# Attention of a language-model block: both heads' q and k split at once and placed by transfers, and ScalarE rounding every step below the diagonal

## The chip, the cores and the metric

The kernel runs on one core of one Trainium2 chip. The metric is the device time of one execution in microseconds; lower is better. The engines are TensorE (PE in the profile, PEld its weight loads), VectorE (DVE), ScalarE (ACT), GpSimd (POOL) and SyncE (SP), which here only issues transfers.

## The reference, cut to what matters

The whole program is a token mixer of four layers, one causal attention and a routed feed-forward, over 2 sequences of 2048 tokens. The change touches the attention alone:

```python
latent_kv = x @ w_kv_down                    # [2, 2048, 128]
k, v = split(latent_kv @ w_kv_up)            # 16 heads of 64
q = x @ w_q
att = einsum('bqhd,bkhd->bhqk', q, k) * 64 ** -0.5
att = softmax(where(causal, att, -inf))
y = einsum('bhqk,bkhd->bqhd', att, v)
```

## The kernel before

**Precision.** The fast matmuls of the attention take rounded 32-bit operands (F32R). To keep the precision of full ones each operand is kept as a high part (rounded) and a low part (what the rounding left, rounded again). Head size is 64, half of the 128 partitions, so scores stack parts: `q_hl` holds q's high part in the own 64 partitions and its low part in the other 64, `k_hh` holds k's high part twice; one matmul of the two gives high x high + low x high. `q_hm` and `k_lo` add high x low, and in a spare row the subtraction of the row maximum. The probabilities e are split too (`e_hi`, `e_lo`), and so is v.

**Jobs and steps.** A job is one head of one sequence (batch); there are 32, numbered g, four to a round (a pair of heads times 2 batches), `hh` within it. The loop runs 7 rounds, the last stands unrolled behind it, and a job -1 in front only prepares. A job has 40 steps (`STEPS`, L881): query blocks qb of 512 columns times key chunks kc of 128, of which 16 lie on the diagonal (512, 384, 256 and 128 columns) and 24 below it (512 each): 17,408 columns. `BELOW` lists the latter.

**What a step does.** TensorE at step s issues the scores of step s + 4 (`LAG`) at L1339 and L1340 into one of 2 banks `ps_s`, then whatever `weave` (L1008) puts at s, then the values of step s at L1351, L1352, L1354 into `ps_o`. ScalarE takes the exponential of the scores (L1233). For two of three steps below the diagonal (`ACT_ROUNDS`) it takes it a second time, from the bank, with rounded output (L1237), and GpSimd makes `e_lo` (L1138, `POOL_SPLITS`); for the third, and on the diagonal, where it first masks (L1151), GpSimd rounds (L1155) and VectorE makes `e_lo` (L1318). The score bank is free after the last exponential that reads it (`scores_free`, L997). e, `e_hi` and `e_lo` have rings of 5.

**What is woven in.** During job g the next job's operands are made. If g is odd, the projections of the next batch's q and k come first, for both heads of the pair at once (64 + 64 partitions): four chunks of 512 tokens, q and k each, L1382 and L1385, into the single bank `ps_m`, drained by ScalarE into `q_raw` and `k_raw` (L1209, L1211). In every job one head is split: ScalarE writes its high parts into place (L1223 to L1225), VectorE the low parts (L1281, L1284), GpSimd the second copy of q's high part (L1168). Compute engines write the other 64 partitions directly. Even jobs also project v for the next batch (L1395), drained to `v_raw`, rounded by GpSimd (L1177), split by VectorE (L1289). Then 40 matmuls for the row maxima (`UNITS`, L1412) into 3 banks `ps_max`, read by VectorE (L1299 with a mask, L1303). They begin at step 3 of an odd job and step 1 of an even one, in the order of chunks.

**Order.** Every engine runs its own program in the order written; engines meet at semaphores alone. `Steps.done(unit)` is the count when all of a unit's increments are in. SyncE's program is this: per job, in the order of steps, a `turn` (L1076) behind each chunk's last maximum (the last at step 37), which writes 512 maxima to memory with one element a piece (L1082), waits for that and reads them back into a row of `q_hm` (L1086); and a `store` (L1068) of 64 rows and of the sums at the steps 3, 11, 23 and 39. In some jobs it first loads weights (L1062, L1063, L1066).

## Time and profile before

| | us |
|---|---|
| median of 3 runs (3438.25 to 3441.5) | 3439.38 |
| the profiled execution | 3431.96 |
| its span, first to last instruction | 3430.2 |

| engine | busy us | share of the span |
|---|---|---|
| TensorE | 3026.6 | 88% |
| VectorE | 2580.7 | 75% |
| GpSimd | 2145.3 | 63% |
| ScalarE | 1922.4 | 56% |

The token mixer and the latent projections run until about 950 us, the attention from there to 2945, the output projection and the routed part behind it. Matmuls are pipelined and their ends are modelled, so the spacing of their starts says more than the duration of one. PEclk is the granted TensorE clock as a share of full speed: 1.00 is 2.4 GHz, 0.50 is 1.2 GHz. In a view of waits each line names who waited for whom. Buffer numbers are left out of names.

### The profile page before, as it was taken

Reading aid. Unit: us, or ns where it says so; the run is one execution under the profiler, and the core shown is the slowest. Engines: PE = TensorE matmul, PEld = TensorE weight load, DVE = VectorE, ACT = ScalarE, POOL = GpSimd, SP = SyncE. Lnnn points to the kernel's source line nnn. Section 1 sums busy time; section 2 is a strip of 40 time slices with the busy share of each in tenths; the row PEclk is TensorE's granted clock in tenths of the full one; section 3 lists DMA queues with packets and bytes.
Section 4 is the critical chain, followed back from the end, with each engine's and each line's share of the span. In section 5 each row is a group of like instructions: output and inputs, shape, how many; then the busy total and the mean of one; then the engine's idle time right before and its main releaser. Section 6 shows DMA issues by size and latency. Waiting matters only on the chain. (4 is left out here: it accounts for less than half of the span.)

```text
span 3430.2 us, 57717 instructions
## 1 busy us (share of the span) xinstructions
PE 3026.6 (88%) x13750; PEld 2186.3 (64%) x13750; DVE 2580.7 (75%) x4834; ACT 1922.4 (56%) x3650; POOL 2145.3 (63%) x2647
## 2 busy tenths in 40 slices
PE   6999999999679989989999989989999999688297
PEld 4677677776446666666666666666666666466186
DVE  6888888887577777777778778778778778465654
ACT  4555555555346666666667666666666666300164
POOL 4565657555437777777777777777778778400154
PEclk9999999999889999999999999999999999799599
DMA  4000100000100000000000000000000000342144
GB/s 136 7 13 1 31 1 25 1 1 13 63 6 12 13 10 10 15 8 14 11 10 14 10 11 14 9 12 12 11 12 12 9 11 9 108 143 104 61 123 90
DMA packets 138666, 100.70 MB, mean 29 GB/s; under 512 B 83936, under 2 KB 115936, under 8 KB 138080
## 3 DMA queue, kind: packets, MB, share of 16 engines
q1 hardware_dynamic: 120160, 74.78, 8.1%
q0 software_dynamic: 7680, 12.72, 1.9%
q10 hardware_dynamic: 10496, 9.51, 0.8%
q14 instruction: 209, 1.71, 0.4%
q8 instruction: 121, 1.98, 0.3%
HBM read 62.76 MB, written 34.21 MB: 28 GB/s over the span
## 5 line engine op out<-in xcount | busy, mean ns | idle before, releaser
L1233 ACT ACTIVATE at_e<-at_ps_s 128x512 f32<-128x512 f32 (+3 forms) x1280 | 675.4, 531 | 495.3 <-PE at_ps_s L1340 454.1
L1138 POOL TENSOR_TENSOR at_e_lo<-at_e,at_e_hi 128x512 fp32r<-128x512 f32 x512 | 699.6, 1374 | 205.5 <-ACT at_e_hi L1237 144.0
L1318 DVE TENSOR_TENSOR at_e_lo<-at_e,at_e_hi 128x512 fp32r<-128x512 f32 (+3 forms) x768 | 519.2, 676 | 117.1 <-POOL at_e_hi L1155 114.6
L1303 DVE TENSOR_REDUCE at_part_max<-at_ps_max 128x1 f32<-128x512 f32 x768 | 516.6, 684 | 100.6 <-PE at_ps_max L1412 93.3
L1412 PE MATMUL at_ps_max<-at_k_hh,at_q_hl 128*128 128x512 f32 (+3 forms) x1280 | 501.4, 409 | 81.9 <-DVE at_part_max L1303 51.6
L1155 POOL TENSOR_SCALAR at_e_hi<-at_e 128x512 fp32r<-128x512 f32 (+3 forms) x768 | 481.6, 627 | 135.4 <-POOL at_e L1151 97.7
L1339 PE MATMUL at_ps_s<-at_q_hl,at_k_hh 128*128 128x512 f32 (+3 forms) x1280 | 480.3, 375 | 45.5 <-ACT at_e_hi L1237 22.1
L1354 PE MATMUL at_ps_o<-at_e_lo,at_v_hi 128*66 128x512 f32 (+3 forms) x1280 | 468.6, 366 | 22.3 <-POOL at_e_lo L1138 14.5
L1351 PE MATMUL at_ps_o<-at_e_hi,at_v_lo 128*66 128x512 f32 (+3 forms) x1280 | 476.0, 372 | 0.5 <-POOL at_e_hi L1155 0.5
L1340 PE MATMUL at_ps_s<-at_q_hm,at_k_lo 128*128 128x512 f32 (+3 forms) x1280 | 471.4, 368 | 0.0
L1352 PE MATMUL at_ps_o<-at_e_hi,at_v_hi 128*66 128x512 f32 (+3 forms) x1280 | 464.1, 363 | 0.0
L470 DVE SCALAR_TENSOR_TENSOR tm_u<-tm_xin,tm_conv_w,tm_u 128x512 f32<-128x512 f32 x384 | 392.3, 1041 | 62.1 <-ACT tm_xin L350 53.0
L1412 PEld LDWEIGHTS at_ps_max<-at_k_hh,at_q_hl 128*128 128x128 f32 x1280 | 243.5, 192 | 183.9 <-DVE at_part_max L1303 75.7
L1339 PEld LDWEIGHTS at_ps_s<-at_q_hl,at_k_hh 128*128 128x128 f32 x1280 | 244.1, 191 | 155.2 <-ACT at_e_hi L1237 36.8
L1299 DVE CUSTOM_DVE_ANT_0 at_ps_max<-at_ps_max,at_mask_qk 128x128 f32<-128x128 f32 (+3 forms) x512 | 251.8, 494 | 72.3 <-PE at_ps_max L1412 64.5
L1237 ACT ACTIVATE at_e_hi<-at_ps_s 128x512 fp32r<-128x512 f32 x512 | 304.4, 594 | 0.0
L1340 PEld LDWEIGHTS at_ps_s<-at_q_hm,at_k_lo 128*128 128x128 f32 x1280 | 244.3, 191 | 39.2
L1354 PEld LDWEIGHTS at_ps_o<-at_e_lo,at_v_hi 128*66 128x66 f32 x1280 | 176.4, 138 | 127.2 <-DVE at_e_lo L1318 18.5
L324 POOL TENSOR_TENSOR tm_u<-tm_u,tm_gate 128x512 f32<-128x512 f32 x128 | 174.0, 1392 | 129.0 <-DVE tm_u L536 129.0
L1352 PEld LDWEIGHTS at_ps_o<-at_e_hi,at_v_hi 128*66 128x66 f32 x1280 | 176.7, 138 | 93.8 <-issue 10.9
L1151 POOL TENSOR_SCALAR_AFFINE_SELECT at_e<-at_e 128x128 f32<-128x128 f32 x512 | 185.3, 362 | 81.1 <-ACT at_e L1233 35.8
L621 PE MATMUL tm_ring_a<-tm_x_hi,tm_w_in_hi 128*128 128x512 f32 x512 | 219.4, 428 | 11.5 <-issue 6.7
(241 smaller groups left out, 5778.2 us busy)
## 6 DMA issues: line engine op xcount, KB each, us to landing
attention_t<-at_o_sb SPq DMA_DIRECT2D x128, 128.0 KB
ro_o_slab<-attention_t SPq DMA_DIRECT2D x8, 2048.0 KB, 11.0
ex_w_up<-in_w_up SPq DMA_DIRECT2D x8, 768.0 KB, 4.1
ex_w_dn<-in_w_dn SPq DMA_DIRECT2D x8, 768.0 KB, 5.9
tm_done<-in_w_in SPq DMA_DIRECT2D x8, 512.0 KB, 4.9
h_mixed<-tm_done SPq DMA_DIRECT2D x8, 512.0 KB, 2.8
la_rows<-h_mixed SPq DMA_DIRECT2D x8, 512.0 KB, 4.6
ro_rows<-h_mixed SPq DMA_DIRECT2D x8, 512.0 KB, 5.2
```

The lines of the kernel that those rows point to most:

```text
L470: dve.scalar_tensor_tensor(out=acc, in0=xin[:, c, j:j + BLK], scalar=conv_w[:, l, c, j:j + 1], in1=acc, op0=ALU.mult, op1=ALU.add).then_in ...
L1138: pool.tensor_tensor(e_lo[sn % E_RING][:, off:], e[sn % E_RING][:, off:], e_hi[sn % E_RING][:, off:].bitcast(F32), ALU.subtract).then_inc( ...
L1155: pool.tensor_scalar(e_hi[sn % E_RING][:, off:], e[sn % E_RING][:, off:], 1.0, 1.0, ALU.mult, ALU.mult).then_inc(e_rounded_pool.sem, 1)
L1233: act.activation(e[sn % E_RING][:, off:], ps_s[sn % S_RING][:, off:], ACT.Exp, scale=SCALE).then_inc(e_ready.sem, 1)
L1303: dve.tensor_reduce(part_max[:, i, u:u + 1], ps_max[n % MAX_RING][:, 0:w], AX.X, ALU.max).then_inc(max_read.sem, 1)
L1318: dve.tensor_tensor(e_lo[sn % E_RING][:, off:], e[sn % E_RING][:, off:], e_hi[sn % E_RING][:, off:].bitcast(F32), ALU.subtract).then_inc(e ...
L1339: pe.matmul(out[:, off:], k_hh[h][:, keys], q_hl[h][:, queries], start=True, stop=False)
L1340: pe.matmul(out[:, off:], k_lo[h][:, keys], q_hm[h][:, queries], start=False, stop=True).then_inc(s_full.sem, 1)
L1351: pe.matmul(out[:, off:], v_lo[b][:, kc, h, :], e_hi[i][:, off:], start=(kc == 0), stop=False)
L1352: pe.matmul(out[:, off:], v_hi[b][:, kc, h, :], e_hi[i][:, off:], start=False, stop=False)
L1354: pe.matmul(out[:, off:], v_hi[b][:, kc, h, :], e_lo[i][:, off:], start=False, stop=(s in ENDS)).then_inc(pv_done.sem, 1)
L1412: pe.matmul(ps_max[n % MAX_RING][:, 0:w], q_hl[hn][:, i * P:(i + 1) * P], k_hh[hn][:, u * QB:u * QB + w], start=True, stop=True).then_inc( ...
```

## The change

- The split is made once for both heads, straight from the bank: ScalarE rounds a projection's chunk into `parts` (128 partitions, 4 kinds, 512 columns, two slots), VectorE subtracts it from the bank (`low`). `q_raw`, `k_raw` and the splits per head go.
- Transfers on SyncE's queue put the parts into the halves. In an odd job `place_first` places the first head with four transfers a chunk and copies the second head's 64 partitions to memory (`second`). In an even job `place_second` places all four chunks at step 0 from there, with 16 transfers.
- TensorE waits for `placed` before the first maximum of a chunk, and before scores. Maxima begin at step 6 of an odd job, step 2 of an even one.
- `ps_m` and the three `ps_max` become one ring of four banks, filled in the order of the weave.
- v is rounded by ScalarE from the bank into place and split by VectorE from the bank; `v_raw` goes.
- ScalarE rounds all 24 steps below the diagonal, by copying e from SBUF once its own exponential is done; the bank is free after the first exponential. GpSimd still makes `e_lo` of the same 16 steps a job, and masks and rounds the diagonal; it has no part in q or v any more.
- Turns, too, wait only until the scores of the job before are done.

```diff
-    S_RING, E_RING, O_RING, MAX_RING = 2, 5, 2, 3
+    S_RING, E_RING, O_RING, M_RING = 2, 5, 2, 4
     DIAGONAL = [kc >= KPQ * qb for qb, kc in STEPS]
     BELOW = [s for s in range(NS) if not DIAGONAL[s]]
-    ACT_ROUNDS = [s for n, s in enumerate(BELOW) if n % 3 != 2]
-    POOL_SPLITS = ACT_ROUNDS
+    ACT_ROUNDS = BELOW
+    POOL_SPLITS = [s for n, s in enumerate(BELOW) if n % 3 != 2]
...
+        parts = [sb(f"at_parts{i}", [P, 4, QB], F32R) for i in range(2)]
+        q_both = [sb(f"at_q_both{h}", [P, 2, T], F32R) for h in range(2)]
+        k_both = [sb(f"at_k_both{h}", [P, 2, T], F32R) for h in range(2)]
+        q_hl, q_hm = [t[:, 0, :] for t in q_both], [t[:, 1, :] for t in q_both]
+        k_hh, k_lo = [t[:, 0, :] for t in k_both], [t[:, 1, :] for t in k_both]
...
-        ps_m = psum("at_ps_m", [P, QB])
...
+            after = NP + NP // 2
             if hh % 2 == 1:
+
                 for n in range(NP):
                     at[n + n // 2].append(("proj", n, n // 2 + n % 2 * NQB))
-            first, after = 3 if hh % 2 == 1 else 1, NP + NP // 2
-            for c in range(NQB):
-                at[first - 1 + (3 if hh % 2 == 1 else 2) * c].append(("split", c, c))
+                    at[n + n // 2 + 1].append(("low", n, n // 2))
+                for c in range(NQB):
+                    at[3 * c + 2].append(("place", c, c))
+                ready = [3 * c + 6 for c in range(NQB)]
+            else:
+
+                at[0] += [("place", c, c) for c in range(NQB)]
+                ready = [2 + c for c in range(NQB)]
...
+            first, last = ready[0], NS - 2
             for n, (i, u) in enumerate(UNITS):
-                s = max(first + n * (last - first) // NU, first + 3 * (i // KPQ))
+                s = max(first + n * (last - first) // NU, ready[i // KPQ])
...
+            def place_first(g, hh, j, c):
+
+                t, cs = parts[c % 2][:].bitcast(F32), slice(c * QB, (c + 1) * QB)
+                own, other = slice(0, HD), slice(HD, P)
+                sp.wait_ge(s_full.sem, s_full.done(g - 1))
+                sp.sem_inc(placing_begun, 1)
+                sp.wait_ge(hi_ready.sem, hi_ready.done(j, 2 * c + 1))
+                sp.dma_start(q_both[0][own, :, cs].bitcast(F32),
+                             t[own, Q_HI:Q_HI + 1, :].broadcast_to([HD, 2, QB])).then_inc(placed[c].sem, 16)
+                sp.wait_ge(lo_ready.sem, lo_ready.done(j, 2 * c + 1))
+                sp.dma_start(q_both[0][other, 0, cs].bitcast(F32), t[own, Q_LO, :]).then_inc(placed[c].sem, 16)
+                sp.wait_ge(hi_ready.sem, hi_ready.done(j, 2 * c + 2))
+                sp.dma_start(k_both[0][other, 0, cs].bitcast(F32), t[own, K_HI, :]).then_inc(placed[c].sem, 16)
+                sp.wait_ge(lo_ready.sem, lo_ready.done(j, 2 * c + 2))
+                sp.dma_start(k_both[0][own, :, cs].bitcast(F32), t[own, K_HI:K_LO + 1, :]).then_inc(placed[c].sem, 16)
+                sp.wait_ge(placed[c].sem, placed[c].done(g))
+                sp.dma_start(second[c], t[other, :, :]).then_inc(kept[c].sem, 16)
+
+            def place_second(g, hh, j, c):
+                t, cs = second[c], slice(c * QB, (c + 1) * QB)
+                own, other = slice(HD, P), slice(0, HD)
+                sp.wait_ge(s_full.sem, s_full.done(g - 1))
+                sp.sem_inc(placing_begun, 1)
+                sp.wait_ge(kept[c].sem, kept[c].done(j))
+                sp.dma_start(q_both[1][own, :, cs].bitcast(F32),
+                             t[:, Q_HI:Q_HI + 1, :].broadcast_to([HD, 2, QB])).then_inc(placed[c].sem, 16)
+                sp.dma_start(q_both[1][other, 0, cs].bitcast(F32), t[:, Q_LO, :]).then_inc(placed[c].sem, 16)
+                sp.dma_start(k_both[1][other, 0, cs].bitcast(F32), t[:, K_HI, :]).then_inc(placed[c].sem, 16)
+                sp.dma_start(k_both[1][own, :, cs].bitcast(F32), t[:, K_HI:K_LO + 1, :]).then_inc(placed[c].sem, 16)
...
-                sp.wait_ge(pv_done.sem, pv_done.done(g - 1))
+                sp.wait_ge(s_full.sem, s_full.done(g - 1))
...
+                j = rnd * B + (hh + 1) // 2
                 for s in range(NS):
                     for what, n, c in todo[s]:
-                        if what == "max_end":
+                        if what == "place" and hh % 2 == 1:
+                            place_first(g, hh, j, c)
+                        elif what == "place":
+                            place_second(g, hh, j, c)
...
+                            c, kind = n // 2, (Q_HI, K_HI)[n % 2]
+
+                            if c < 2:
+                                act.wait_ge(placed[c + 2].sem, placed[c + 2].done(g - 1))
+                                act.wait_ge(kept[c + 2].sem, kept[c + 2].done(j - 1))
                             else:
-                                act.activation(k_raw[:, cs], ps_m[:], ACT.Copy).then_inc(proj_drained.sem, 1)
+                                act.wait_ge(placed[c - 2].sem, placed[c - 2].done(g + 1))
+                                act.wait_ge(kept[c - 2].sem, kept[c - 2].done(j))
+                            act.activation(parts[c % 2][:, kind, :], bank[:], ACT.Copy).then_inc(hi_ready.sem, 1)
                         elif what == "v":
 
-                            act.wait_ge(v_split.sem, v_split.done(jv, c - 1))
+                            act.wait_ge(pv_done.sem, pv_done.done(g - 1))
                             act.wait_ge(v_full.sem, v_full.done(jv, c + 1))
-                            act.activation(v_raw[c % 2][:], ps_m[:].rearrange("p (t h n) -> p t h n", t=KPQ, h=2),
-                                           ACT.Copy).then_inc(v_drained.sem, 1)
-                        elif what == "split":
-                            cs = slice(c * QB, (c + 1) * QB)
-
-                            act.wait_ge(pv_done.sem, pv_done.done(g - 1))
-                            act.wait_ge(proj_drained.sem, proj_drained.done(j, 2 * (c + 1)))
-                            act.activation(q_hl[hn][hi, cs], q_raw[hi, cs], ACT.Copy).then_inc(q_hi.sem, 1)
-                            act.activation(k_hh[hn][hi, cs], k_raw[hi, cs], ACT.Copy).then_inc(k_hi.sem, 1)
-                            act.activation(k_hh[hn][other, cs], k_raw[hi, cs], ACT.Copy).then_inc(k_dup.sem, 1)
+                            act.activation(v_hi[bv][:, c * KPQ:(c + 1) * KPQ, :, 0:HD],
+                                           bank[:].rearrange("p (t h n) -> p t h n", t=KPQ, h=2),
+                                           ACT.Copy).then_inc(v_rounded.sem, 1)
...
+                            act.wait_ge(e_ready.sem, e_ready.done(g + on, sn + 1))
+                            act.activation(e_hi[sn % E_RING][:, off:], e[sn % E_RING][:, off:],
+                                           ACT.Copy).then_inc(e_rounded_act.sem, 1)
...
+                        if what == "low":
+                            hi, lo = ((Q_HI, Q_LO), (K_HI, K_LO))[n % 2]
+                            bank = ps_m[order.index(("proj", n)) % M_RING]
+                            dve.wait_ge(hi_ready.sem, hi_ready.done(j, n + 1))
+                            dve.tensor_tensor(parts[c % 2][:, lo, :], bank[:], parts[c % 2][:, hi, :].bitcast(F32),
+                                              ALU.subtract).then_inc(lo_ready.sem, 1)
...
-                    pe.wait_ge(los.sem, los.done(g, 2 * (qb + 1)))
-                    pe.wait_ge(q_hi2.sem, q_hi2.done(g, qb + 1))
-
-                pe.wait_ge(*scores_free(g, s - S_RING))
+                    pe.wait_ge(placed[qb].sem, placed[qb].done(g))
+
+                pe.wait_ge(e_ready.sem, e_ready.done(g, s - S_RING + 1))
...
+                def fresh(what, n):
+
+                    i = order.index((what, n))
+                    before, m = order[i - M_RING]
+                    if before == "proj":
+                        pe.wait_ge(lo_ready.sem, lo_ready.done(j, m + 1))
+                    elif before == "v":
+                        pe.wait_ge(v_split.sem, v_split.done(jv, m + 1))
+                    else:
+                        pe.wait_ge(max_read.sem, max_read.done(g + 1 if i >= M_RING else g, m + 1))
+                    return ps_m[i % M_RING]
...
-                                pe.wait_ge(los.sem, los.done(g + 1, 2 * (i // KPQ) + 1))
-                                pe.wait_ge(k_dup.sem, k_dup.done(g + 1, i // KPQ + 1))
-
-                            pe.wait_ge(max_read.sem, max_read.done(g + 1, n + 1 - MAX_RING))
+                                pe.wait_ge(placed[i // KPQ].sem, placed[i // KPQ].done(g + 1))
+
+                            bank = fresh(what, n)
```

## Rows read from the trace of the kernel before

**Rows 1.** Busy time by stretch, columns named first; one of several alike.

```profile
core 0: us, PE busy (x) PEld busy (x) DVE busy (x) ACT busy (x) POOL busy (x), PEclk, DMA share, GB/s
1500.00:1750.00 250.00, 231.77 (x1083) 163.53 (x1081) 195.51 (x379) 163.55 (x318) 188.95 (x253) 0.98 0.07 11
```

**Rows 2.** The same: even, odd, even job; sum of four; odd: steps 14-39.

```profile
1614.00:1674.70 60.70, 54.97 (x274) 40.27 (x272) 51.35 (x97) 39.02 (x76) 48.54 (x65) 0.97 0.08 14
1674.70:1735.70 61.00, 59.30 (x268) 40.44 (x266) 46.11 (x93) 41.69 (x82) 45.10 (x61) 1.00 0.07 10
1735.70:1799.20 63.50, 55.98 (x272) 40.98 (x272) 49.05 (x97) 38.79 (x76) 47.80 (x65) 0.95 0.07 10
...
sum 245.80, PE 229.35 PEld 162.06 DVE 192.29 ACT 160.94 POOL 185.93; mean PE 57.34 PEld 40.51 DVE 48.07 ACT 40.24 POOL 46.48
...
1703.40:1735.70 32.30, 32.11 (x159) 23.66 (x158) 26.16 (x56) 18.86 (x39) 26.55 (x37) 1.00 0.06 10
```

**Rows 3.** TensorE's timeline (start us, us, instruction): v's projection, fed stretch, q's.

```profile
1515.08 1.05 PE L1395 MATMUL at_ps_m<-at_w_v,c_t 128*128 128x128 f32 x8
...
1656.74 0.39 PE L1339 MATMUL at_ps_s<-at_q_hl,at_k_hh 128*128 128x512 f32 x1
1656.97 0.39 PE L1340 MATMUL at_ps_s<-at_q_hm,at_k_lo 128*128 128x512 f32 x1
...
1675.29 1.88 PE L1382 MATMUL at_ps_m<-x_t,at_w_q 128*128 128x512 f32 x4
```

**Rows 4.** TensorE's waits, 1500 to 2500: total us, times, longest.

```profile
PE at_ps_max L1412 <- DVE at_part_max L1303: 28.2, 21, 2.9
PE at_ps_s L1339 <- ACT at_e_hi L1237: 11.8, 16, 1.2
PE at_ps_max L1412 <- DVE at_q_hl L1281: 11.0, 8, 1.4
```

**Rows 5.** Busy time by stretch again, behind a gap of TensorE.

```profile
1505.00:1511.00 6.00, 5.93 (x15) 4.17 (x16) 5.20 (x12) 1.63 (x3) 4.19 (x8) 0.50 0.13 27
1511.00:1514.00 3.00, 3.00 (x18) 2.39 (x18) 1.90 (x5) 2.07 (x5) 2.83 (x4) 1.00 0.00 0
```

**Rows 6.** SyncE's queue: its waits, 1500 to 2500 us.

```profile
SPq L1086 <- DMA attention_max_row<-at_minus_max: 474.9, 58, 10.0
```

**Rows 7.** SyncE's timeline at the starts of an even and an odd job.

```profile
1613.84 0.39 SPq L1082 DMA_DIRECT2D attention_max_row<-at_minus_max  x1
...
1622.17 0.49 SPq L1073 DMA_DIRECT2D attention_t<-at_o_sb  x1
1622.85 0.29 SPq L1074 DMA_DIRECT2D attention_sums<-at_o_sb  x1
1623.40 1.07 SPq L1062 DMA_DIRECT2D at_w_q<-in_w_q  x1
1624.57 0.38 SPq L1063 DMA_DIRECT2D at_w_k<-in_w_k  x1
...
1683.91 0.28 SPq L1074 DMA_DIRECT2D attention_sums<-at_o_sb  x1
```

**Rows 8.** ScalarE's timeline: an exponential and the second one.

```profile
1656.09 0.60 ACT L1233 ACTIVATE at_e<-at_ps_s 128x512 f32<-128x512 f32 x1
1656.59 0.59 ACT L1237 ACTIVATE at_e_hi<-at_ps_s 128x512 fp32r<-128x512 f32 x1
```

**Rows 9.** Groups, 1500 to 2500 us: busy us, mean ns | idle before, releasers.

```profile
L1155 POOL TENSOR_SCALAR at_e_hi<-at_e 128x512 fp32r<-128x512 f32 (+3 forms) x389 | 245.2, 630 | 68.7 <-POOL at_e L1151 51.0 <-ACT at_e L1233 16.4 <-issue 1.0
...
L1223 ACT ACTIVATE at_q_hl<-at_q_raw 64x512 fp32r<-64x512 f32 x65 | 41.0, 631 | 3.2 <-PE at_ps_o L1354 1.7 <-issue 0.6
```

**Rows 10.** DMA issues: count, KB each, median us to landing.

```profile
ex_w_dn<-in_w_dn SPq DMA_DIRECT2D x8, 768.0 KB, 5.9
...
h_mixed<-tm_done SPq DMA_DIRECT2D x8, 512.0 KB, 2.8
...
at_w_q<-in_w_q SPq DMA_DIRECT2D x8, 128.0 KB, 2.2
```

121 lines of the change are left out of this document (36 added, 85 removed).

## The prediction

> **What bounds the kernel now.** I looked first at the busy time by stretch [rows 1]. From 1012 to 2945 us the attention runs, and there TensorE is busy 231 of 250 us, VectorE 195, GpSimd 188, ScalarE 163. TensorE bounds it, but a share near nine tenths says nothing of where the rest is. So I cut out four jobs in a row (a job is one head of one batch; even jobs prepare the second head of their batch, odd ones the first head of the next batch) and then one odd job by its steps [rows 2]. The two even jobs take 60.7 and 63.5 us (mean 62.1), and of the sum of 245.8 us 60.8 are left for an odd one: 122.9 a pair. In the odd job shown, of 61.0 us, steps 14 to 39 fill 32.3, of which TensorE is busy 32.1: nothing is to be had there. Steps 0 to 13 take the other 28.7. All that an edit can win lies in steps 0 to 13, and in even jobs in one more place.
>
> How much is that? In a fed stretch a 512-column matmul starts every 0.23 us [rows 3]. A job has six passes (two for scores, three for values, one for the maxima) over 17,408 columns, that is 204 tiles, times 0.229 us: 46.7 us. An even job adds four values' projections of some 0.9 us, an odd one eight projections (four of q at 1.7 us, the row's 1.88 less the tail that the next matmul overlaps, and four of k at half that): 50.3 and 57.0 us. Against 62.1 and 60.8 the pair has 15.6 us to lose or win. The waits of TensorE [rows 4] name the owners: VectorE reading maxima late, scores waiting for ScalarE's second exponential, the low half of q. The last two stand at lines that the change touches, and the first is late because VectorE is held by others of them. The rest is clock: after a gap of 2.9 us (the longest of [rows 4]) the granted clock is 0.50 for some 6 us, then 1.00 again [rows 5], which costs about 3.2 us a time.
>
> Last I read SyncE, because the change gives it new work. It runs in program order, and each turn of the maxima holds it: 474.9 us in 58 waits for the tiny transfer to memory, 8.2 us each [rows 6]. The last turn of a job is issued as the job ends. For the even job that starts at 1614.0 SyncE issues it at 1613.84, makes the stores that stand behind it until 1623.14, and loads weights until 1624.95 [rows 7]. So SyncE reaches step 0 of this job 9.1 us after TensorE does, 11.0 with the weights, which every second even job loads. The odd job that starts at 1674.7 shows 1683.91 + 0.28: 9.5 us. Today nothing needs it there.
>
> **Part by part.** (1) ScalarE rounds all 24 steps below the diagonal, by copying e. Each frees the score bank one ScalarE instruction (0.59 us) sooner; the score waits of 11.8 us per 1000 us [rows 4] go. It costs 8 more ScalarE instructions a job, at 0.59 us (from the banks [rows 8]) to 0.63 (from SBUF, on 64 partitions [rows 9]): about 5 us. Each copy also waits for its own exponential; no row shows that on ScalarE, which today starts the second 0.50 us after the first, before that ends [rows 8]. The nearest is GpSimd after its own mask, 0.20 us a time (51.0 us over the 16 diagonal steps of some 16 jobs) [rows 9]. So a pair costs 0.60 + 0.20 + 0.50 = 1.30 us against TensorE's 6 x 0.229 = 1.37 for a full step (bounds 1.0 with neither gap nor order, 1.4 with 0.3). I take it as hidden under TensorE, with little left over.
>
> (2) GpSimd loses 8 roundings of 0.63 us a job, the copy of q's high half and the roundings of v; VectorE loses 8 subtractions on 64 partitions and gains, on average, 4 on 128; ScalarE loses 12 splits of 0.63 us (7.6 us) and more than pays for the 8 copies with them [rows 9]. None of these engines is the bound, so all this is worth only the early waits, at best most of the 15.6 us.
>
> (3) The halves are placed by transfers, and these stand in SyncE's order. **Even job.** Sixteen transfers are issued at step 0. TensorE asks for the first maximum at step 2, after 1.14 (five full tiles) + 0.98 (two full, three of 384 columns) + 0.46 (two full) = 2.6 us, and there waits for all four transfers of chunk 0. SyncE is there at 9.2 or 11.0, mean 10.1. Issue: 0.5 us for a store of 64 rows, up to 1.07 for two pieces a row, as the weights have [rows 7]; two of each kind at 0.5 and 0.75 make 2.5 us (bounds 2.0 and 3.1). Landing of the last: 2.2 us, as a 128 KB load takes; a load of 768 KB at once takes 5.9 [rows 10]. So chunk 0 is there at 14.8 us (bounds 13.0 and 17) and TensorE stands still for 12.2 us. Then the clock is down: 3.2 us. While TensorE stands, the other engines catch up, so the old early waits go; v no longer goes through GpSimd, so the wait at step 23 goes. I leave 0.6. Sum: 50.3 + 12.2 + 3.2 + 0.6 = 66.3, or 4.2 more than 62.1.
>
> **Odd job.** The projection of chunk c stands at steps 3c and 3c+1, its transfers at 3c+2, and the buffer of parts has two slots. SyncE starts at 9.5; the halves are long ready, and its wait before the copy to memory is for the placement of the job before, so nothing holds it: four transfers until 12.0 (landed 14.2), the 512 KB copy until 12.5, landed 3.5 us later (at least the 2.8 of 512 KB in memory, at most the 5.9 of 768 KB [rows 10]): 16.0. ScalarE may write chunk 2 only then, at its step 6, and behind that wait stands the exponential of step 10, which TensorE needs for its scores at step 8. TensorE: steps 0 to 5 are 10.9 us of work (5.7 and four projections, 5.2) and I add 0.4; step 6 meets the first maximum after scores and a projection (0.2 + 1.7) at 13.2 and waits to 14.2; its values (0.7) and step 7 (2.1) bring it to step 8 at 17.0, and the exponential is there at 16.0 + 0.6 + 0.4 = 17.0: just in time (with the copy at 5.9 us it is 2.4 late). Chunk 1 follows with a store between, issued until 15.9, landed 18.1, its copy to memory at 19.9; TensorE asks for it at step 9, at 20.6. So one wait of 1.0 us and no fall of the clock. The work up to step 14 is 25.3 us (13.4 of scores and values, 10.3 of projections, 1.6 of maxima): 25.3 + 0.4 + 1.0 = 26.7, and 0.5 for the old kind of wait: 27.2 against 28.7. The maxima start at step 6, not 3, which moves three of them behind step 14: 32.3 + 0.6 = 32.9. Sum 60.1, or 0.7 less than 60.8. Behind chunk 2 SyncE has a turn (8.2 us) before chunk 3, which is placed at some 32 us and asked for at step 25, at 42: covered.
>
> **The sum.** 16 even jobs at +4.2 and 15 odd ones at -0.7: 67 - 10 = 57 us. The first preparation, with nothing beside it, 3 us more (its transfers in a row against fewer splits; bounds -5 and +8). The profiled execution took 3431.96 us (span 3430.2); 3432 + 60 = 3492. The median of the runs is 7.4 us above it: **3499 us**.
>
> Two rules of the Trainium skill bear on this, and no term above needs them. In "DMA: Bandwidth & Descriptors", Anatomy of one DMA, a transfer is given 2.0 us fixed plus its bytes over 436 GB/s; for the last one, of 256 KB, an estimate of 2.6 us against the 2.2 that I took, which would be 16 x 0.4 = 6 us more. In "TensorE: Matmul & The Clock Gate", on oscillation in real kernels, waits for transfers between bursts of matmuls bring the clock down in every round; [rows 5] agrees, for a wait on another engine. If it did not hold here, 16 x 3.2 = 51 us fall away: 3448.
>
> **The rivals.** (A) The forecast: own range 3460 to 3545, chance 0.61. (B) Transfers are slow: 64 partitions each side, four reads of one buffer, 5.9 us instead of 4.7 for a chunk and as much for the copy to memory. Even jobs lose 1.5 us more; in odd ones step 8 is 2.4 us late and the clock goes with it, 4 us: 16 x 1.5 + 15 x 4 = 84 more, 3583. Chance 0.11. For: no row shows such a transfer. Against: SyncE's issue, not the data, sets the pace at 2.5 us for 768 KB. (C) ScalarE becomes the bound in steps 24 to 35: if the copy's wait is 0.3 us or more, and with what the stores and v take, 2 us a job, 3561; 0.08. (D) Faster. The place is the start of the even jobs: if chunk 0 lands by 13.0 and the clock stays up, the job is 50.3 + 10.4 + 0.3 = 61.0 (1.1 less), and an odd one without the 1.0 and 0.4 is 58.9 (1.9 less): 46 us, 3393. It decides when stall plus clock of an even job come under 11.5 us. For: the 15.6 us a pair are real. Against: 9.1 us of SyncE's lag are in the trace and nothing in the change shortens them. 0.13. (E) Both cancel within 0.2%, about what a measurement of this kernel can tell from no change: 0.07.
>
> **How the numbers follow.** Faster 0.13, same 0.07, slower 0.80 (A, B, C). The range, 3405 to 3580, leaves out two thirds of D and half of B.
>
> **What would show it.** In each even job TensorE's maxima matmul waits once, 10 to 14 us, for a transfer into the q and k tiles, and the clock is 0.5 behind it; busy TensorE in the attention falls under 225 of 250 us. In odd jobs the first maximum waits about 1 us, and ScalarE up to 3 us for the copy to memory. The waits for low halves and for GpSimd's split are gone, steps 14 to 39 stay at 32 to 33 us. I am wrong if SyncE reaches the first placement within 5 us of the job's start, or if the even jobs are under 62 us.

## The result, and the profile after

The kernel after takes 3623.37 us (median; 3618.13 to 3625.31) beside 3439.55 for the kernel before in the same comparison (3438.25 to 3441.5): ratio 1.0532, interval 1.0513 to 1.0550. It is slower by 184 us, where the prediction had 60. The profiled execution took 3625.31 us, its span is 3623.6 with a mean granted clock of 0.921. Of the 193.4 us by which the span grew, 192.4 lie between the start of the first attention job and the end of the last (2144.2 us against 1951.8).

The busy time by stretch comes first, as in [rows 1, 2]: an even, an odd, an even job with weights and an odd one; then steps 14 to 39 of the first two; then the gap in the first job and four stretches of 3 us, three behind that gap and one in the first odd job, behind its own wait.

```profile
core 0: us, PE busy (x) PEld busy (x) DVE busy (x) ACT busy (x) POOL busy (x), PEclk, DMA share, GB/s
1540.50:1606.10 65.60, 53.87 (x272) 41.03 (x272) 37.15 (x86) 37.52 (x70) 32.34 (x44) 0.90 0.28 58
1606.10:1671.80 65.70, 61.34 (x268) 41.00 (x266) 42.11 (x93) 40.48 (x76) 35.47 (x49) 0.97 0.41 90
1671.80:1742.30 70.50, 54.32 (x276) 41.27 (x273) 38.98 (x89) 38.48 (x72) 34.47 (x48) 0.88 0.26 56
1742.30:1809.00 66.70, 61.91 (x261) 41.08 (x259) 41.41 (x91) 40.31 (x75) 34.94 (x48) 0.95 0.39 88
1571.80:1606.10 34.30, 34.30 (x181) 26.08 (x179) 25.91 (x56) 23.82 (x45) 21.47 (x30) 1.00 0.07 10
1639.20:1671.80 32.60, 32.60 (x162) 24.19 (x160) 26.40 (x59) 22.94 (x43) 22.29 (x31) 1.00 0.25 50
1544.00:1555.00 11.00, 0.00 (x0) 0.00 (x0) 0.00 (x0) 1.03 (x2) 1.40 (x2) 0.59 0.46 112
1555.00:1558.00 3.00, 2.90 (x12) 2.62 (x13) 0.93 (x5) 0.50 (x1) 0.00 (x0) 0.50 1.07 229
1558.00:1561.00 3.00, 3.00 (x12) 2.08 (x12) 2.06 (x7) 1.92 (x5) 1.80 (x3) 0.71 1.07 229
1561.00:1564.00 3.00, 3.00 (x17) 2.24 (x16) 2.86 (x7) 0.92 (x3) 2.35 (x6) 1.00 1.07 229
1626.00:1629.00 3.00, 2.88 (x8) 1.33 (x7) 1.57 (x5) 1.51 (x4) 1.33 (x4) 0.67 0.98 206
```

The four jobs are longer than those of [rows 2], yet steps 14 to 39, 34.3 and 32.6 us, have TensorE busy throughout. In the mean of all jobs they take 34.1 us in an even job (36.2 before, with the wait at step 23 that is gone) and 34.0 in an odd one (32.35 before). Steps 0 to 13 grow from 25.9 to 34.1 us and from 28.7 to 33.3. The loss is there, but for what odd jobs lose at their end (below). VectorE, ScalarE and GpSimd are all busy for less of a job than before, so none of them is the bound. TensorE does nothing at all for 11 us, and the clock behind it is 0.50, then 0.71, then 1.00; in the odd job it falls to 0.67.

TensorE's waits from 1500 to 2500 us say for what, one of ScalarE's shows a second place, and SyncE's longest stands as it did in [rows 6] (total us, times, longest):

```profile
PE at_ps_m L1425 <- DMA at_k_both<-attention_second: 88.6, 7, 16.2
ACT at_parts L1224 <- DMA attention_second<-at_parts: 51.4, 8, 9.6
PE at_ps_m L1425 <- DMA at_k_both<-at_parts: 25.5, 7, 5.5
PE at_ps_m L1425 <- DVE at_parts L1286: 7.3, 13, 1.4
SPq L1120 <- DMA attention_max_row<-at_minus_max: 527.4, 60, 10.7
```

The maxima's matmul waits for a placement once in each even job, 12.7 us, and once in each odd one, 3.6 us (over all jobs 13.5 and 3.4). The waits of [rows 4] are gone; the short one for VectorE's `at_parts` is new, and comes from the ring of banks that the maxima now share with the projections. SyncE's timeline of the even job that starts at 1540.5, and then of the odd one at 1606.1:

```profile
1546.41 0.21 SPq L1120 DMA_DIRECT2D at_q_both<-attention_max_row  x1
1546.83 0.49 SPq L1077 DMA_DIRECT2D attention_t<-at_o_sb  x1
1547.51 0.28 SPq L1078 DMA_DIRECT2D attention_sums<-at_o_sb  x1
1548.61 0.65 SPq L1104 DMA_DIRECT2D at_q_both<-attention_second  x1
1549.31 0.60 SPq L1106 DMA_DIRECT2D at_q_both<-attention_second  x1
1549.95 0.60 SPq L1107 DMA_DIRECT2D at_k_both<-attention_second  x1
1550.59 0.60 SPq L1108 DMA_DIRECT2D at_k_both<-attention_second  x1
...
1616.55 0.38 SPq L1070 DMA_DIRECT2D at_w_v<-in_w_v  x1
1617.22 1.29 SPq L1087 DMA_DIRECT2D at_q_both<-at_parts  x1
```

The four transfers of chunk 0 leave in 2.6 us, as predicted; by the DMA records the last of them lands at 1554.9, 3.7 us after its issue ends and 6.3 after the first issue. The later chunks are issued 2.65 us apart, and chunks 1 and 2 land 3.4 us apart: 768 KB in 3.4 us is the 229 GB/s of the stretches above, whose DMA share is 1.07. From there on the data set the pace, not SyncE. The page gives the DMA issues by their tiles (count, KB each, median us to landing):

```profile
attention_second<-at_parts SPq DMA_DIRECT2D x64, 512.0 KB, 5.4
at_q_both<-at_parts SPq DMA_DIRECT2D x64, 256.0 KB, 3.3
at_k_both<-at_parts SPq DMA_DIRECT2D x64, 256.0 KB, 3.7
at_q_both<-attention_second SPq DMA_DIRECT2D x64, 256.0 KB, 5.1
at_k_both<-attention_second SPq DMA_DIRECT2D x64, 256.0 KB, 5.8
```

ScalarE's timeline in the odd job shows the wait for the copy to memory, and the exponential behind it:

```profile
1616.93 0.96 ACT L1239 ACTIVATE at_e<-at_ps_s 128x512 f32<-128x512 f32 x2
1625.87 0.60 ACT L1224 ACTIVATE at_parts<-at_ps_m 128x512 fp32r<-128x512 f32 x1 [7.98 <-DMA attention_second<-at_parts]
1626.36 0.38 ACT L1239 ACTIVATE at_e<-at_ps_s 128x256 f32<-128x256 f32 x1
```

For the whole attention I took from TensorE's timeline where each job and step begins (by its scores' matmuls, 40 steps a job), and from the DMA records when transfers land; us from the job's start, means over 16 even and 15 odd jobs. "First issue" is SyncE's first placement:

| kernel | even job | odd job | first issue, even | chunk 0 landed, even / odd | step 3, even | step 8, odd |
|---|---|---|---|---|---|---|
| before | 62.04 | 61.09 | | | 5.2 | 17.1 |
| after, predicted | 66.3 | 60.1 | 10.1 | 14.8 / 14.2 | | 17.0 |
| after, measured | 68.25 | 67.25 | 10.2 | 16.8 / 16.9 | 18.1 | 22.1 |

16 x 6.2 + 15 x 6.2 = 192 us: the two kinds of job share the loss equally, where I had put all of it into the even ones.

One part of it stands at no transfer. Jobs 3, 7, 11, 15, 19 and 23 are the last of a pass of the loop, and behind their last step TensorE stands still for 3.1 to 3.6 us; "issue" means that the trace names nobody it waits for:

```profile
1274.55 0.49 PE L1342 MATMUL at_ps_s<-at_q_both,at_k_both 128*128 128x512 f32 x1 [3.38 <-issue]
```

That last step takes 3.85 us in the mean of the six (0.76 before), while job 27, behind which the loop ends, has 0.46 (4.71 before): 6 x 3.1 - 4.25 = 14 us of the 192.

### The profile page after: what moved, and what is told of

Read it like the earlier page. It is cut to its first block and busy times, and to the rows that moved or that the text cites. A ratio compares the mean times of both kernels' runs of the same rounds, so it can differ in the third digit from the quotient of the medians.

```text
span 3623.6 us, 57878 instructions
## 1 busy us (share of the span) xinstructions
PE 3047.9 (84%) x13750; PEld 2216.9 (61%) x13750; DVE 2332.6 (64%) x4706; ACT 1894.1 (52%) x3522; POOL 1774.5 (49%) x2199
## 5 line engine op out<-in xcount | busy, mean ns | idle before, releaser
L1425 PE MATMUL at_ps_m<-at_k_both,at_q_both 128*128 128x512 f32 (+3 forms) x1280 | 480.3, 401 | 292.1 <-DMA at_k_both<-attention_second 215.7
L1307 DVE TENSOR_REDUCE at_part_max<-at_ps_m 128x1 f32<-128x512 f32 x768 | 523.7, 687 | 212.0 <-PE at_ps_m L1425 202.7
L1303 DVE CUSTOM_DVE_ANT_0 at_ps_m<-at_ps_m,at_mask_qk 128x128 f32<-128x128 f32 (+3 forms) x512 | 253.4, 495 | 457.6 <-PE at_ps_m L1425 455.6
L1322 DVE TENSOR_TENSOR at_e_lo<-at_e,at_e_hi 128x512 fp32r<-128x512 f32 (+3 forms) x768 | 444.8, 580 | 136.8 <-POOL at_e_hi L1189 85.9
L1244 ACT ACTIVATE at_e_hi<-at_e 128x512 fp32r<-128x512 f32 x768 | 485.5, 632 | 74.0 <-ACT at_e L1239 3.4
L1342 PE MATMUL at_ps_s<-at_q_both,at_k_both 128*128 128x512 f32 (+3 forms) x1280 | 489.1, 382 | 28.8 <-issue 20.0
L1425 PEld LDWEIGHTS at_ps_m<-at_k_both,at_q_both 128*128 128x128 f32 x1280 | 248.6, 199 | 392.7 <-issue 267.0
L1343 PE MATMUL at_ps_s<-at_q_both,at_k_both 128*128 128x512 f32 (+3 forms) x1280 | 480.5, 375 | 0.0
L1342 PEld LDWEIGHTS at_ps_s<-at_q_both,at_k_both 128*128 128x128 f32 x1280 | 251.1, 196 | 136.3 <-issue 31.5
L1189 POOL TENSOR_SCALAR at_e_hi<-at_e 128x512 fp32r<-128x512 f32 (+3 forms) x512 | 278.4, 544 | 99.9 <-POOL at_e L1185 96.6
L1343 PEld LDWEIGHTS at_ps_s<-at_q_both,at_k_both 128*128 128x128 f32 x1280 | 250.8, 196 | 39.2
L653 PE MATMUL tm_ring_d<-tm_w_out,tm_u 128*128 128x256 f32 x1024 | 227.2, 379 | 1.6 <-POOL tm_u L324 1.5
```

The costliest lines, as they stand in the source:

```text
L1244: act.activation(e_hi[sn % E_RING][:, off:], e[sn % E_RING][:, off:], ACT.Copy).then_inc(e_rounded_act.sem, 1)
L1307: dve.tensor_reduce(part_max[:, i, u:u + 1], bank[:, 0:w], AX.X, ALU.max).then_inc(max_read.sem, 1)
L1322: dve.tensor_tensor(e_lo[sn % E_RING][:, off:], e[sn % E_RING][:, off:], e_hi[sn % E_RING][:, off:].bitcast(F32), ALU.subtract).then_inc(e ...
L1342: pe.matmul(out[:, off:], k_hh[h][:, keys], q_hl[h][:, queries], start=True, stop=False)
L1343: pe.matmul(out[:, off:], k_lo[h][:, keys], q_hm[h][:, queries], start=False, stop=True).then_inc(s_full.sem, 1)
L1425: pe.matmul(bank[:, 0:w], q_hl[hn][:, i * P:(i + 1) * P], k_hh[hn][:, u * QB:u * QB + w], start=True, stop=True).then_inc(max_full.sem, 1)
```

## The experiments

Edits are against the kernel after unless another is named. Each ratio is to the kernel before, timed beside it; its own median lay between 3431 and 3440 us in these comparisons, so the times of two runs can be set against each other to some 10 us. Where an expectation names e1, e2, e3, e7 or e11, it means runs 1, 2, 3, 6 and 9.

**1. The second head's placements four steps early**, chunks 0 to 2, ahead of the last turn.

```
+        EARLY = (0, 1, 2)
...
+                    if s == NS - 4 and hh % 2 == 1 and more:
+                        for c in EARLY:
+                            place_second(g + 1, hh + 1, j, c)
...
-                        elif what == "place":
+                        elif what == "place" and c not in EARLY:
```

> The changed kernel, but the second head's chunks 0 to 2 are placed in the odd job before, once all its scores are issued (step 36), ahead of the last turn; chunk 3 as before. Theory 1 (the loss of an even job is one wait for a transfer that SyncE issues late, and the half clock behind it): the 13.5 us wait and some 3 us of clock go, even jobs fall from 68.2 to about 52 us, odd ones stay at 67, perhaps 1 us more since the store behind the last turn is later: 3623 - 16 x 16 + 10 = about 3375 us. Rival (the extra DMA traffic and the shared ring of banks slow the whole job): even jobs stay above 60 us and the time above 3500.

3412.04 us (ratio 0.994, 0.9918 to 0.9962). Even jobs fall from 68.25 to 55.2 us, odd ones stay at 66.9. Chunk 0 is issued 4.2 us before the job and is there at 2.8 (means); TensorE still waits 1.3 us a job at step 2. The price of the late placement in even jobs is 13.0 us each, some 210 us in all, and with it gone the changed kernel is just ahead of the old one. The odd jobs' loss is a separate one.

**2. The read-back of the maxima later**, so that SyncE doesn't wait between a turn's write and its read. The write stays; the wait and the read go eight steps on (step 12 of the next job for the last chunk).

```
             def turn(g, hh, c):
...
-                sp.wait_ge(max_out[c].sem, max_out[c].done(g + 1))
-                sp.dma_start(q_hm[hn][row:row + 1, cs].bitcast(F32), max_row[:, cs]).then_inc(turned[c].sem, 16)
+            def turn_in(g, h, c):
...
+                    if runs and s == 12:
+                        turn_in(g, hh % 2, NQB - 1)
+                    if s in ins:
+                        turn_in(g + 1, (hh + 1) % 2, ins[s])
```

> The changed kernel, but SyncE no longer waits within a turn: the read-back of the maxima is issued 8 steps later, the last one's at step 12 of the next job. Theory 1a (SyncE's lag of 9 us is the larger part of the late landing): it reaches the placements 1 to 3 us after the job's start, chunk 0 of an even job lands at 8 to 9 us in place of 16.8, its wait falls from 13.5 to about 6 us with the clock still down, and in odd jobs chunk 0 lands by 11, where TensorE asks for it at 11 to 13: 16 x 8 + 15 x 6 = about 220 us less, 3400 us. Rival 1b (the transfers themselves are slow, 4 to 5 us behind the last issue and queued behind each other, and the lag counts little): under 80 us less, above 3540.

3530.74 us (1.0281, 1.0251 to 1.0312): 93 us less, where 1a wanted some 220 and 1b under 80. Even jobs 65.7, odd 63.5. SyncE now reaches the placements 1.6 us into an even job instead of 10.2 (3.2 into an odd one), but an even job still waits 9.5 us: from the first issue to the last landing of chunk 0 it takes some 11 us instead of 6.6. SyncE's timeline of an odd job (it starts at 1586.6; the maxima's write was issued at 1586.4) shows where they go:

```profile
1590.57 5.36 SPq L1090 DMA_DIRECT2D at_q_both<-at_parts  x1
```

One issue, elsewhere 0.60 us, lasts 5.36 while the maxima's write of the last turn is under way. So the wait was not all: what is issued behind the 512 writes of 4 bytes is held up too. In the DMA records the 4-byte packets of this write have all started by 1588; it is packets of 512 bytes of the weights' load issued behind it that last up to 4.9 us.

**3. Both** (all four chunks early, and the read-back later).

> Both edits of the two runs before together, all four chunks of the second head placed early. Theory 1: even jobs about 52 us, odd ones about 60 (57 of work, some 3 of the old waits): 3623 - 16 x 16 - 15 x 7 = about 3260 us, below the kernel before. Rival (what is moved only turns up elsewhere, as a later wait for the last turn's row, the stores or the copy to memory): above 3350.

3388.63 us (0.9863, 0.9836 to 0.9889), the fastest version here that computes all of the reference: 1.4% under the kernel before. Even jobs 56.6, odd 64.0. It missed 3260, and its SyncE at the start of an odd job shows the same held issue as in run 2:

```profile
1535.09 0.39 SPq L1117 DMA_DIRECT2D attention_max_row<-at_minus_max  x1
...
1538.50 0.67 SPq L1088 DMA_DIRECT2D at_q_both<-at_parts  x1
1539.23 6.67 SPq L1091 DMA_DIRECT2D at_q_both<-at_parts  x1
1546.01 0.59 SPq L1093 DMA_DIRECT2D at_k_both<-at_parts  x1
```

**4. The kernel before, with the rounding alone.** ScalarE rounds all steps below the diagonal by copies of e.

```
-    ACT_ROUNDS = [s for n, s in enumerate(BELOW) if n % 3 != 2]
-    POOL_SPLITS = ACT_ROUNDS
+    ACT_ROUNDS = BELOW
+    POOL_SPLITS = [s for n, s in enumerate(BELOW) if n % 3 != 2]
...
-                            act.activation(e_hi[sn % E_RING][:, off:], ps_s[sn % S_RING][:, off:], ACT.Exp,
-                                           scale=SCALE).then_inc(e_rounded_act.sem, 1)
+                            act.wait_ge(e_ready.sem, e_ready.done(g + on, sn + 1))
+                            act.activation(e_hi[sn % E_RING][:, off:], e[sn % E_RING][:, off:],
+                                           ACT.Copy).then_inc(e_rounded_act.sem, 1)
...
-                pe.wait_ge(*scores_free(g, s - S_RING))
+                pe.wait_ge(e_ready.sem, e_ready.done(g, s - S_RING + 1))
```

> The kernel before with one part of the change alone: ScalarE rounds all 24 steps below the diagonal by copying e, scores wait for the first exponential only. Theory (ScalarE has room, GpSimd and the score banks are relieved): 1 to 2 us less a job, about 3400 us; steps 14 to 39 of an odd job stay at 32.3. Rival C of the prediction (each copy waits for its exponential and ScalarE becomes the bound): steps 14 to 39 grow to 33 to 35 us, and the time is 3440 to 3500.

3423.53 us (0.9968, 0.9956 to 0.9981): 11 us to the good. Even jobs 60.9 (before 62.0), odd 61.9 (61.1). ScalarE isn't the bound, steps 14 to 39 of an odd job take 32.4 us as before (32.35), and rival C falls. So the rounding is no part of the slowdown. The shared ring of banks and v's new path have no run of their own; runs 1 and 9, which leave both as they are, bound what they can cost.

**5. TensorE kept busy while it waits**: 45 matmuls on old data ahead of an even job's first maximum, into a bank that is overwritten.

```
+                            if u == 0 and i == 0 and hh % 2 == 0:
+                                idle = fresh(what, n)
+                                for _ in range(BUSY):
+                                    pe.matmul(idle[:], k_hh[h][:, 0:P], q_hl[h][:, 0:QB], start=True, stop=True)
```

> The changed kernel, and before the first maximum of an even job TensorE, where it would stand idle for 13.5 us, does 45 matmuls of 512 columns (10.3 us) into the bank that the maximum then overwrites; nothing else is moved. Theory 1 (the half clock behind the wait is a cost of its own, 2.9 us by the excess of steps 2 to 5 over the idle time): the clock stays up and even jobs are 2.5 to 3 us shorter: 3575 us. Rival (at half clock the other engines would have been late anyway, so the clock costs nothing): within 10 us of 3623.

3591.86 us (1.047, 1.044 to 1.050). 32 us come off where 48 were expected, and in another place: even jobs keep their length (68.45), odd ones lose 2.5 us (64.7). Of these 1.3 are the standstill where the loop goes back, which is gone (the last step of those six jobs takes 0.57 us instead of 3.85; why the matmuls remove it isn't shown). The other 1.2 stand in steps 0 to 13, with SyncE's waits within the turns at 8.2 us, where the profile of the kernel after has 8.8; runs 1, 4 and 6 have 8.1 to 8.3 as well, so that difference is between executions and not the edit's. The busy time by stretch over an even job's start says why the even jobs don't gain:

```profile
1537.00:1547.00 10.00, 10.00 (x46) 8.24 (x45) 0.29 (x1) 1.78 (x4) 2.55 (x2) 1.00 0.15 32
1547.00:1551.00 4.00, 0.48 (x3) 0.06 (x1) 0.00 (x0) 0.00 (x0) 0.00 (x0) 1.00 0.89 229
1551.30:1554.30 3.00, 3.00 (x12) 2.71 (x13) 1.02 (x5) 0.59 (x1) 0.00 (x0) 0.50 1.07 231
```

The 45 matmuls are over 4 us before the chunk lands, and behind those 4 us the clock is 0.50 all the same. What the low clock costs an even job was therefore not measured by this run. It can be read from the kernel after beside run 10, whose even jobs don't wait there: steps 2 to 5 take 20.8 us, 7.3 without the wait of 13.5, and 5.1 in run 10. So it costs 2.2 us, where I had 3.2.

**6. A third slot for parts**, so that chunk 2 needn't wait for chunk 0's copy to memory.

```
-        parts = [sb(f"at_parts{i}", [P, 4, QB], F32R) for i in range(2)]
+        parts = [sb(f"at_parts{i}", [P, 4, QB], F32R) for i in range(3)]
...
-                                act.wait_ge(placed[c + 2].sem, placed[c + 2].done(g - 1))
-                                act.wait_ge(kept[c + 2].sem, kept[c + 2].done(j - 1))
+                                last = (3, 1, 2)[c]
+                                act.wait_ge(placed[last].sem, placed[last].done(g - 1))
+                                act.wait_ge(kept[last].sem, kept[last].done(j - 1))
```

> The changed kernel with three slots of parts in place of two, so that ScalarE's drain of chunk 2 in an odd job, and the exponential of step 10 behind it, wait for no transfer of the same job. Theory (ScalarE's wait for the copy to memory, until 19.2 us, is what holds TensorE at step 8, which starts at 22.1): step 8 starts 2 us sooner, odd jobs fall from 67.3 to about 65: 3590 us. Rival (the wait is covered by TensorE's own wait for chunk 0 and by its half clock): step 8 and the time stay, within 10 us of 3623.

3578.80 us (1.0431, 1.0405 to 1.0458). Odd jobs 65.1, step 8 at 20.1 instead of 22.1. Half of these two microseconds isn't the slot's: SyncE's turns are shorter here, as in run 5, chunk 0 lands 0.8 us sooner in odd jobs, and even jobs shrink too (67.2). Beside run 5, which shares that, step 8 starts 1.0 us sooner: one of the six lost microseconds of an odd job is ScalarE's wait for the copy to memory. It reached TensorE at step 7, by the wait for VectorE's `at_parts` seen above (9.1 us in 10 of the 15 odd jobs of the kernel after, none there in this run).

**7. The maxima's write from ScalarE's queue**, the read-back later as in run 2.

```
+                    for c in [c for what, _, c in todo[s - 1] if what == "max_end"] if s else []:
+                        cs = slice(c * QB, (c + 1) * QB)
+                        act.wait_ge(max_step.sem, max_step.done(g + 1, c + 1))
+                        act.dma_start(max_row[0, cs].rearrange("(t p) -> p t", p=P),
```

> As e2 (read-back later), and the write of the maxima, 512 elements of 4 bytes, is issued from ScalarE's queue in place of SyncE's. In e2 SyncE came to the placement at 2.3 us, but chunk 0 landed at 12.2, ten us behind its first issue, against 6.6 in the changed kernel. Theory 1c (the small elements of the last turn hold SyncE's queue for 8 us whether SyncE waits or not; on a queue of their own they don't): chunk 0 lands at 9, the wait of an even job falls to 6 us, odd jobs to 60: about 3400 us. Rival 1d (they hold the 16 DMA engines, whichever queue they come from): as e2, about 3530 us.

3521.77 us (1.0248, 1.0217 to 1.0279), beside 1.0281 (1.0251 to 1.0312) on SyncE's own: no difference clear of the noise, and 1c falls. An odd job's start, ScalarE's queue and SyncE's:

```profile
1583.67 0.37 ACTq L1249 DMA_DIRECT2D attention_max_row<-at_minus_max  x1
...
1587.09 0.67 SPq L1087 DMA_DIRECT2D at_q_both<-at_parts  x1
1587.81 4.98 SPq L1090 DMA_DIRECT2D at_q_both<-at_parts  x1
```

SyncE's issue is held for 4.98 us by a write on the other queue. The Trainium skill ("DMA: Bandwidth & Descriptors", Issuing engines are not separate DMA queues) says that transfers from any engine end on the same 16 DMA engines; this run agrees in that another queue doesn't help, but which part the two queues share it doesn't show.

**8. All three together**: the edits of run 3, and the write on ScalarE's queue as in run 7.

> As e3 (second head placed early, read-back later) with the write of the maxima on ScalarE's queue. Theory 1c: even jobs 51 to 52 us, odd ones 59 to 60, 3250 us. Rival 1d: as e3, about 3390 us.

3445.81 us (1.0046, 1.0026 to 1.0067): 57 us worse than run 3 and far from either expectation. Even jobs 58.6, odd 65.6. Its trace has two waits of TensorE that run 3 lacks or has smaller: 35 us at step 5 of eight even jobs for a placement, and 20 us in ten odd jobs at step 19 for a read-back (5 in run 3). Why the write costs more on ScalarE's queue once the placements are early stays open.

**9. The same bytes in 128 pieces of 16 instead of 512 of 4**, nothing moved. Each query then subtracts another query's maximum, so the run prices the transfer and is no version to use.

```
-                sp.dma_start(max_row[0, cs].rearrange("(t p) -> p t", p=P),
+                sp.dma_start(max_row[0, cs].rearrange("(p t) -> p t", p=P),
```

> The changed kernel, SyncE's order as it is, but a turn writes the 512 maxima in pieces of four neighbours (128 pieces of 16 bytes in place of 512 of 4). The row then holds them in another order, so each query subtracts another query's maximum; nothing else differs, and the work and its times are the same. Theory (the write's 8 us are its 512 small elements; they hold SyncE, and where SyncE doesn't wait, the DMA engines): the wait within a turn falls from 8 to 3 us or less, SyncE reaches the placements 5 us sooner, chunk 0 of an even job lands at 11 to 12 in place of 16.8, its wait falls from 13.5 to 8.5, and odd jobs lose their 3.2 us wait and part of the clock: 16 x 5 + 15 x 5 = about 155 us less, 3470 us. Rival (the 8 us are a fixed latency of the way to memory and back): within 20 us of 3623.

3413.35 us (0.9936, 0.9915 to 0.9957): 210 us under the kernel after, more than the whole slowdown, from one changed access pattern. Even jobs 60.9, odd 61.4. Its waits from 1500 to 2500 us, and SyncE's timeline of the odd job that starts at 1548.6:

```profile
PE at_ps_m L1425 <- DMA at_k_both<-attention_second: 42.3, 8, 7.7
SPq L1120 <- DMA attention_max_row<-at_minus_max: 150.7, 66, 5.4
```

```profile
1548.50 0.35 SPq L1116 DMA_DIRECT2D attention_max_row<-at_minus_max  x1
1550.94 0.21 SPq L1120 DMA_DIRECT2D at_q_both<-attention_max_row  x1
```

2.3 us a wait instead of 8.8. SyncE reaches the placements at 2.9 us in even jobs and 3.6 in odd ones. The placements themselves land hardly faster (medians of 3.1 and 3.6 us from parts, 5.1 and 5.8 from memory, beside 3.3, 3.7, 5.1 and 5.8 in the kernel after), so the gain came through SyncE's earlier arrival. The Trainium skill ("DMA: Bandwidth & Descriptors", Rules for kernel authors) says that a strided last dimension becomes one descriptor per element and advises to rearrange it; the DMA records agree, with 128 x 512 packets of 4 bytes fewer in this run and 128 x 128 of 16 bytes in their place, and SyncE's wait puts 6.5 us on 512 such elements.

**10 and 11. Run 3 with the edit of run 9, and run 3 with the edit of run 6.**

> As e3 (second head placed early, read-back later), with the write in pieces of four as in e11 (each query subtracts another query's maximum). Theory: in odd jobs of e3 one issue of SyncE took 6.7 us behind the small elements and chunk 0's last transfer was issued at 10.8; now at 7, no wait at step 6, the copy to memory by 12, odd jobs 60 us or less, even ones 52: about 3260 us. Rival: SyncE's queue is held by the bytes of the placements themselves, as e3, 3389 us.

3296.87 us (0.9595, 0.9572 to 0.9617). Even jobs 52.7, odd 62.2: what the placement would bring if the maxima's write were short.

> As e3, with three slots of parts as in e7; nothing is left out of the computation. Theory (both effects are apart from each other): e7 took 2.1 us from each odd job, mostly at step 8; e3's step 8 still waits for the copy to memory at 16.4 us; 15 x 2 = 30 us less than e3: 3360 us. Rival (in e3 ScalarE's wait is covered): 3389 us.

3403.17 us (0.9916, 0.9891 to 0.9941), 15 us above run 3: step 8 of an odd job at 17.7 instead of 18.0, and a new wait of 1.2 us at step 19 for a read-back. With step 8 no longer late there is little for a third slot to give.

**12. The kernel before in pieces of 16 bytes**, the same edit as in run 9.

> The kernel before, with the one edit of the run before last but one: the 512 maxima of a chunk go to memory as 128 pieces of 16 bytes rather than 512 of 4 bytes, so each query subtracts another query's maximum. In the changed kernel that edit took 210 us off. The question is what those 6 us of each write and read-back cost where no placement stands behind them. Theory: nothing or nearly so, since the next job's shares are sent from SyncE a step ahead of need; 3425 to 3440 us, and the 210 us are a price that only the change made due. Rival: the maxima's write is late for the next job's first steps in the kernel before as well (PE's waits of 2.9 and 3.2 us on the read-back in the odd and even jobs), and then 1 to 2 us of each of 32 jobs go: 3375 to 3405 us.

3405.89 us beside 3431.79 (0.9932, 0.9914 to 0.9949), 26 us less: between the two. Odd jobs don't change (61.0), even ones fall from 62.0 to 60.7. They fall where a pass of the loop begins: the six even jobs there take 64.7 us in the kernel before and 61.6 in this run, and those in the middle of a pass 60.8 in both. TensorE waits there for GpSimd's low half at step 4, and GpSimd stands idle ahead of its copy of q's high half (L1168). The waits of GpSimd from 1500 to 2500 us, for the kernel before and then for this run:

```profile
POOL at_q_hm L1168 <- issue: 16.4, 5, 5.8
```

```profile
POOL at_q_hm L1168 <- issue: 6.5, 4, 1.7
```

As at the end of a pass, the trace names nobody that GpSimd waits for. So nothing here leads from SyncE's wait to GpSimd, and how the write of small pieces lengthens that standstill isn't shown. The same write costs 26 us in the kernel before and some 210 in the kernel after. And in pieces of 16 bytes the two kernels stand at 0.9932 and 0.9936: but for this one write the change would have made no difference that these runs can tell.

## Why the prediction was right or wrong

**Right: direction, mechanism and place in the even jobs.** SyncE reaches the first placement at 10.2 us (10.1), issues chunk 0 in 2.6 us (2.5), TensorE stands still once, 13.5 us (12.2), the clock behind it costs 2.2 us (3.2), and of the old waits nothing is left, the one at step 23 included. Run 1 shows it by moving the transfers and nothing else. That 10.2 fits 10.1 so well is in part luck. In the even jobs that begin a pass of the loop (4 to 24) SyncE is there at 7.8 us where I had 9.2, because TensorE has just stood still for 3.3 us while SyncE went on; in those in the middle of a pass it comes at 11.9 where I had 11.0.

**Wrong in size there: the landing.** I took 2.2 us for the last transfer, from a 128 KB load [rows 10]. It lands 4.0 us after its issue ends (mean of 16), with 768 KB under way at 229 GB/s. So chunk 0 is there at 16.8, not 14.8, just within my bound of 17. The row of 768 KB at 5.9 us, which I used only for the rival, was the nearer one: 6.6 us from first issue to landing. The even jobs' miss is 16 x 1.95 = 31 us. In each the wait is 1.3 us longer (chunk 0 comes 2.0 late, and TensorE asks for it 0.7 later than I had it), the clock costs 1.0 less, and the rest, for which I left 0.6, is 2.3. Even without a wait the 50.3 us of work were too few: the even jobs of run 10 take 52.7. The Trainium skill's figure ("DMA: Bandwidth & Descriptors", Anatomy of one DMA), by which I had estimated 2.6 us for 256 KB, is given there for transfers that GpSimd issues; these are SyncE's, over 64 partitions, and the profile page of the kernel after shows 3.3 to 5.8 us for the same size.

**The step that failed: the odd job, "just in time", with one wait of 1.0 us and no fall of the clock.** It carries 15 x 7.15 = 107 us of the miss; with the 31 above that is 138, where the spans miss by 193.4 - 60 = 133. Each link came late. SyncE's first issue is at 11.1, not 9.5: 0.6 us of that is the longer turn, and the rest v's weights, which SyncE loads between the stores and the placements and which I hadn't counted [rows 7]. Chunk 0 lands at 16.9, not 14.2: 5.8 us from its first issue, where I had 4.7. The copy to memory lands at 19.2, not 16.0 (5.2 us, where I took 3.5 from a copy within memory). Step 8 begins at 22.1 instead of 17.0. The exponential that I had put in the way there wasn't what held TensorE: in the job shown it starts 20.3 us into the job and ends at 1626.7, and the scores of step 8 start at 1628.6. The copy reached TensorE a step earlier, by the shared ring of banks (run 6). I had found that this chain had no slack at all, and had noted that a copy of 5.9 us makes it 2.4 late; a chain with three uncertain durations and no slack should have been forecast late. TensorE's wait of 3.4 us at step 6 and the one of 0.6 at step 7 then bring the clock down in odd jobs too: steps 0 to 13 take 33.3 us, and 27.4 in run 9, where neither wait is left (I had 27.2). So of these 5.9 us 1.9 are the clock. What is left of the odd jobs' miss, about 1 us each, is the standstill at the loop's end, 14 us in all; no term of the prediction had it, every run made from the kernel after but run 5 has it too, and its cause stays open. Rival B was this case, at 0.11 and 3583: even jobs 4.2 + 1.5 = 5.7 us above the kernel before and odd ones -0.7 + 4 = 3.3, where 6.2 and 6.2 were measured. The range ended at 3580 because I let half of B out.

**Rivals.** C fell by run 4; a copy that waits for its own exponential was hidden, as taken. D wanted chunk 0 by 13.0 us with the clock up; it is what runs 1, 3 and 10 make by edits, and in run 10 both conditions hold and the time is 3297, under D's 3393. My argument against D, that nothing in the change shortens SyncE's lag, stood. A had the sign of the even jobs right and that of the odd ones wrong.

**What I read and did not question.** The 8.2 us of each turn [rows 6] entered the sum as a fact of the kernel. Runs 9 and 12 show that 6 of them come from how 2 KB are cut up. The slowdown needs this and the placements behind it: run 9 takes it away by the write alone, and run 1 by the place of three chunks alone.

**Left open.** A version that sends the maxima in 16-byte pieces and still gives each query its own (VectorE's columns would need another order) was not tried. What holds SyncE's issue behind small writes was seen in time only, not in the queue itself. So is what TensorE and GpSimd stand still for where a pass of the loop ends or begins.

## What to carry to other kernels

Before moving work onto a queue, list what already stands there ahead of it and what that waits for: a write that cost 26 us while no placement stood behind it cost some 210 once placements did. Size a transfer by the nearest row in bytes and in company, not by a small lone one, and where a chain of several such sizes has no slack, forecast it late, with the clock's fall. A transfer of 4-byte pieces is worth rearranging before anything is put behind it.

## What the runs showed of the hardware

- Writing 2 KB to memory as 512 pieces of 4 bytes held SyncE for 8.8 us, as 128 pieces of 16 bytes for 2.3 us (the kernel after and run 9); 8.2 us in the kernel before.
- While the 4-byte write is under way, a single issue on SyncE's queue lasted 5.4 and 6.7 us instead of 0.6, and 5.0 us when the write was on ScalarE's queue (runs 2, 3, 7).
- Transfers of 256 KB over 64 partitions that follow one another landed after 3.3 to 3.7 us from SBUF and 5.1 to 5.8 us from memory; those from memory together moved 229 GB/s (the kernel after).
- TensorE busy for 10 us at full clock fell to 0.50 behind a gap of 4 us as behind one of 13 (run 5 and the kernel after); steps 2 to 5 of an even job then took 2.2 us longer than at 1.00 (the kernel after beside run 10).
